# A graph transformer layer on one core: x loaded already turned, centred weights, four buffers, stores of the groups gathered ahead issued by SyncE, and the merge later in a step

**Profile.** The page is one execution under the profiler, slowest core; times in us unless marked ns, Lnnn a source line. Parts: engine busy times, 40 slices in busy tenths (PEclk is TensorE's granted clock), DMA queues, the critical chain, the costliest instruction groups (busy, mean ns, idle before and its releaser), DMA issues. The chain is left out here.

```text
span 3334.4 us, 77167 instructions
## 1 busy us (share of the span) xinstructions
PE 2924.4 (88%) x21485; PEld 2379.3 (71%) x21486; DVE 2617.4 (78%) x4677; ACT 1702.3 (51%) x5803; POOL 1631.7 (49%) x1757
## 2 busy tenths in 40 slices
PE   5998527888898898898898988988599999999999
PEld 3556426777777777777777777777478888888888
DVE  4567437889899899899998998998577777777775
ACT  3543114666666666666666666666443333333333
POOL 1477757777777777777777776776000000000000
PEclk8998768999999999999999999999799999999999
DMA  5466877777777777677777777776210100000000
GB/s 166 152 220 232 290 260 207 197 209 197 195 208 201 197 205 204 193 210 193 194 200 203 201 202 204 199 198 180 81 52 27 33 21 20 21 20 21 20 17 8
DMA packets 356692, 504.70 MB, mean 151 GB/s; under 512 B 155809, under 2 KB 258614, under 8 KB 348740
## 3 DMA queue, kind: packets, MB, share of 16 engines
q0 software_dynamic: 90336, 322.80, 33.5%
q1 hardware_dynamic: 266212, 180.12, 18.7%
HBM read 409.57 MB, written 93.12 MB: 151 GB/s over the span
## 5 line engine op out<-in xcount | busy, mean ns | idle before, releaser
L907 POOL DMA_INDIRECT gat<-scratch_table,idx x1376 | 1323.0, 961 | 497.1 <-issue 399.4
L1236 PE MATMUL ps_s<-msg,oh 128*128 128x272 f32 x4000 | 1012.5, 401 | 7.0 <-DVE msg L1093 7.0
L1236 PEld LDWEIGHTS ps_s<-msg,oh 128*128 128x128 f32 x4000 | 732.8, 191 | 140.4 <-DVE msg L1093 6.4
L1510 ACT ACTIVATE h<-ps_h,fsh,fsc 128x512 f32<-128x512 f32 (+1 forms) x416 | 290.8, 750 | 546.0 <-PE ps_h L1711 546.0
L970 ACT ACTIVATE acc<-acc,sc 128x33 f32<-128x33 f32 x2000 | 458.9, 340 | 208.0 <-DVE acc L1081 204.4
L1093 DVE TENSOR_TENSOR msg<-gat,ps_m 128x2048 f32<-128x2048 f32 x250 | 559.4, 2278 | 0.0
L1464 POOL DMA_DIRECT2D out<-y x12 | 9.1, 760 | 911.7 <-DVE y L1666 911.7
L961 ACT ACTIVATE tmp<-ps_s,sc 128x33 f32<-128x33 f32 x2000 | 384.5, 304 | 17.2
L950 ACT CAST oh<-ps_o 128x1024 f32<-128x1024 bf16 x250 | 259.3, 1037 | 184.9 <-PE ps_o L1176 180.9
L1553 DVE CAST h_hi<-h 128x1024 fp32r<-128x1024 f32 (+1 forms) x208 | 137.3, 660 | 239.4 <-ACT h L1510 239.3
L1213 PE MATMUL ps_e<-ident,e 128*16 128x128 f32 x1000 | 131.8, 275 | 198.5 <-DVE e L1045 198.5
(11 more groups left out here) (204 smaller groups left out, 5307.0 us busy)
## 6 DMA issues: line engine op xcount, KB each, us to landing
d16r<-scratch_dst SPq DMA_DIRECT2D x250, 256.0 KB
scratch_ahead<-stage POOLq DMA_DIRECT2D x30, 1152.0 KB, 5.7
gat<-scratch_ahead POOLq DMA_DIRECT2D x30, 1152.0 KB
scratch_acc<-acc SPq DMA_DIRECT2D x250, 136.0 KB
gat<-scratch_table,idx POOLq DMA_INDIRECT x1376
a<-in_a SPq DMA_DIRECT2D x250, 64.0 KB
scratch_table<-trow POOLq DMA_DIRECT2D x49, 144.0 KB, 2.3
am<-scratch_acc SPq DMA_DIRECT2D x12, 544.0 KB, 4.2
```

What stands on the lines that cost most here:

```text
L907: pool.indirect_dma_start(out=gat[:, s, c, :], out_offset=None, in_=scr["table_rows"], in_offset=bass.IndirectOffsetOnAxis(ap=idx[:, g * C ...
L1236: last = pe.matmul(ps_s[j][:, 0:SUMS], oh[:, s, j, c, :], msg[:, 2 * (s % 2) + j, c, :], start=(c == 0), stop=(c == C - 1), skip_group_che ...
L1510: act.activation(hid[:, m, 0:n * P], ps_h[2 * layer + m][:, 0:n * P], ACT.Relu, bias=sh[:, layer, x * KD + m:x * KD + m + 1], scale=sc[:, ...
```

**Timings so far.**

| | us |
|---|---|
| time, median of 3 runs | 3333.99 (3333.58 to 3334.73) |
| the profiled execution, time / span | 3336.03 / 3334.4 |
| gathers ahead (stage<-scratch_table), first and last start | 133.5 and 469.8 |
| last store of a group gathered ahead issued | 473.41 |
| first DMA issue of the edge stage (idx<-in_src) | 484.01 |
| first loads of GpSimd in the edge stage, after 15.47 us idle | 489.46 |
| the chain that ended last begins (xm<-scratch_xmix, expert stage) | 2386.53 |
| from 1000 to 1400 us: PE / DVE / ACT / POOL busy | 357.72 / 361.65 / 256.09 / 292.46 |
| gathers of the edge stage x1376: busy / idle before them for issue / all idle before them | 1323.0 / 399.4 / 497.1 |
| granted TensorE clock from 1000 to 1400 us | 1.00 |

**Task.**

```python
xn = _layernorm(x, axis=-1)
x = x + _L0_gnn_ref(xn, edge_attr_16, edge_attr_4, ..., src, dst) \
      + _L0_mix_ref(xn[None], ...)[0]
x = x + _L0_ffn_ref(_layernorm(x, axis=-1)[None], ...)[0]

def _layernorm(x, axis=-1, eps=1e-05):
    m = jnp.mean(x, axis=axis, keepdims=True)
    v = jnp.var(x, axis=axis, keepdims=True)
    return (x - m) / jnp.sqrt(v + eps)

# _L0_gnn_ref: H = 8 heads, D = 32, T = 4
feat_src = (feat @ W_n).reshape(N, H, D)
el = jnp.einsum('nhd,hdt->nht', feat_src, attn_l)
er = jnp.einsum('nhd,hdt->nht', feat_src, attn_r)
em = jnp.einsum('ef,hft->eht', e_pro, attn_m)
e = (left + right + em_e) / 3.0          # el[src], er[dst], em, each summed with mask over t
e = jnp.where(e > 0, e, NEG_SLOPE * e)
e_max = jax.ops.segment_max(e, dst, num_segments=N)
e_exp = jnp.exp(e - e_max[dst])
a = e_exp / jax.ops.segment_sum(e_exp, dst, num_segments=N)[dst]
rst = jax.ops.segment_sum(feat_src[src] * a[:, :, None], dst, num_segments=N)

# _L0_mix_ref: linear attention
q, k, v = jnp.split(x @ Wqkv, 3, axis=-1)
q = jax.nn.softmax(q, axis=-1) * SCALE ; k = jax.nn.softmax(k, axis=2)
context = jnp.einsum('bhnd,bhne->bhde', k, v)
out = jnp.einsum('bhde,bhnd->bhne', context, q) ... @ Wout, then a layer norm with gamma
```

**Patch.**

- x comes a second time from memory, already turned (`xT`), straight into the tile that the projections read. The mean is taken off by weights from which the mean of each column is subtracted once; the reciprocal standard deviation is multiplied in when the projections are copied out of PSUM. The normalized copy, its transposes on TensorE and their copies fall away.
- Four buffers in place of two for the table rows, for the reloaded x and for the output (which now shares the place of `kexp`); loops unrolled.
- SyncE in place of GpSimd stores the 30 groups gathered ahead: 16 before the output loop, 11 inside it, one after every fourth tile, and 3 behind it.
- The edge stage starts with an index load of 8 groups; the rest and `gvisit` come behind, and GpSimd waits for them at group 7.
- In a step of the edge stage `absent` and `group_maxima`, which read the sums of two steps before, come behind `over_terms`, `join` and `leak`.
- ScalarE issues half of the small weight loads; some semaphores are joined, in the expert stage too.

```diff
 PRE = 30
+EARLY = 16
 AHEAD = [0, 1] + [8 + i * (G - 8) // (PRE - 2) for i in range(PRE - 2)]
 XB = 4
+XC = 7
...
-            trow = early.enter_context(nc.sbuf_tensor("trow", [P, 2, ROW], F32))
+            trow = early.enter_context(nc.sbuf_tensor("trow", [P, XB, ROW], F32))
...
-        xre = sb("xre", [P, 2, D])
+        xre = sb("xre", [P, XB, D])
         mixo = sb("mixo", [P, 2, D])
-        mixf = sb("mixf", [P, 2, D])
         kexp = sb("kexp", [P, XB, D])
+        mixf = kexp
...
-        xn = sb("xn", [P, 2, D])
+        cen = sb("cen", [P, P])
+        rstd_x = sb("rstd_x", [P, NT])
...
                 if t >= XB:
-                    sp.wait_ge(xn_ok, t - XB + 1)
+                    sp.wait_ge(stats, t - XB + 1)
                 sp.dma_start(xin[:, t % XB, :], io["x"][t]).then_inc(x_in[t % XB], 16)
...
+            def load_xT(c):
+
+                if c >= 2:
+                    sp.wait_ge(xT_in[c % 2], 16 * (c // 2))
+                sp.dma_start(xq[:, c * XC:(c + 1) * XC, :], io["xT"][:, c * XC:(c + 1) * XC, :]).then_inc(xT_in[c % 2], 16)
+
+            def load_xs(first, last):
+                for t in range(first, last):
+                    load_x(t)
+                    if t % XC == XB and t // XC + 2 < NT // XC:
+                        load_xT(t // XC + 2)
...
-                for side, name in enumerate(("attn_l", "attn_r")):
-                    sp.dma_start(bd[rows, h // 4, HT * side + T * h:HT * side + T * h + T],
-                                 io[name][h]).then_inc(blocks_in, 16)
+                sp.dma_start(bd[rows, h // 4, T * h:T * h + T], io["attn_l"][h]).then_inc(weights_in, 16)
+            load_x(0)
+            load_xT(0)
             for t in range(1, XB):
                 load_x(t)
+            load_xT(1)
...
+            def store_ahead(i):
+                sp.wait_ge(staged[i % 2], 16 * C * (i // 2 + 1))
+                sp.dma_start(scr["ahead"][i], stage[:, i % 2, :, :].rearrange("p c n -> p (c n)")) \
+                    .then_inc(ahead_out[i % 2], 16)
+
+            for i in range(EARLY):
+                store_ahead(i)
...
             def reload(t, s):
-                if later(t):
-                    sp.wait_ge(mixf_ok, t - 1)
-                sp.dma_start(xre[:, s, :], io["x"][row_of(t), :, :].rearrange("a p n -> (a p) n")) \
-                    .then_inc(xre_in[s], 16)
+                if t >= XB:
+                    sp.wait_ge(mixf_ok, t - XB + 1)
+                sp.dma_start(xre[:, t % XB, :], io["x"][t]).then_inc(x_in[t % XB], 16)
 
             def store_mix(t, s):
                 sp.wait_ge(mixf_ok, t + 1)
-                sp.dma_start(scr["xmix"][row_of(t), :, :].rearrange("a p n -> (a p) n"),
-                             mixf[:, s, :]).then_inc(mix_out[s], 16)
-
-            tiles(sp, (reload, 0), (store_mix, 2))
+                sp.dma_start(scr["xmix"][t], mixf[:, t % XB, :]).then_inc(mix_out[t % XB], 16)
+
+            turns = dict(zip(range(6, NT, 4), range(EARLY, PRE)))
+            tiles(sp, (reload, 0), (store_mix, 3), unrolled=True, at={t: partial(store_ahead, i) for t, i in turns.items()})
+            for i in range(EARLY + len(turns), PRE):
+                store_ahead(i)
...
-                pool.dma_start(scr["table"][row_of(t), :, :].rearrange("a p n -> (a p) n"),
-                               trow[:, s, :]).then_inc(table_out[s], 16)
-
-            tiles(pool, (store_table, 0))
-            pool.wait_ge(pidx_in, 16)
-            pool.wait_ge(table_out[0], 16 * ((NT + 1) // 2))
-            pool.wait_ge(table_out[1], 16 * (NT // 2))
-
-            def store_ahead(i):
-                pool.wait_ge(staged[i % 2], 16 * C * (i // 2 + 1))
-                pool.dma_start(scr["ahead"][i], stage[:, i % 2, :, :].rearrange("p c n -> p (c n)")) \
-                    .then_inc(ahead_out[i % 2], 16)
...
-                    if c == C // 2 - 1 and i > 0:
-                        store_ahead(i - 1)
 
             for i in range(PRE):
                 gather_ahead(i)
-            store_ahead(PRE - 1)
-            pool.wait_ge(ahead_out[0], 16 * ((PRE + 1) // 2))
-            pool.wait_ge(ahead_out[1], 16 * (PRE // 2))
...
             def spread(t, s):
                 act.wait_ge(var_ok, t + 1)
-                act.activation(rstd[:, s, :], mv[:, s, 1:2], ACT.Sqrt, bias=eps[:, 0:1]).then_inc(std, 1)
-
-            def turn(t, s):
-
-                act.wait_ge(turn_ps, t + 1)
-                settle(act)
-                act.copy(flat(xq, t), ps_tr[s][:, :, :].rearrange("p k n -> p (k n)")).then_inc(turn_ok, 1)
+                act.activation(rstd_x[:, t:t + 1], mv[:, s, 1:2], ACT.Sqrt, bias=eps[:, 0:1]).then_inc(std, 1)
 
             def keep_row(t, s):
                 act.wait_ge(proj, t + 1)
-                if later(t):
-
-                    act.wait_ge(table_out[s], (t - s) * 8)
-                act.copy(trow[:, s, :], ps_ft[s][:, 0:ROW]).then_inc(trow_ok, 1)
-                act.copy(flat(er_f, t), ps_ft[s][:, ROW:ROW + HT]).then_inc(trow_ok, 1)
-
-            tiles(act, (spread, 0), (turn, 1), (keep_row, 2))
+                act.wait_ge(rstd_ok, t + 1)
+                if t >= XB:
+
+                    act.wait_ge(table_out[t % XB], 16 * (t // XB))
+                act.mul(trow[:, t % XB, :], ps_ft[s][:, 0:ROW], rstd_x[:, t:t + 1]).then_inc(trow_ok, 1)
+                act.mul(er_f[:, t, :], ps_ft[s][:, ROW:ROW + HT], rstd_x[:, t:t + 1]).then_inc(trow_ok, 1)
+
+            tiles(act, (spread, 0), (keep_row, 2), unrolled=True)
...
-                act.copy(flat(ktile, t), ps_qk[s][:, D:2 * D]).then_inc(kept, 1)
-                act.copy(flat(xq, t), ps_qk[s][:, 0:D]).then_inc(kept, 1)
-                act.copy(vtile[:, row_of(t), 0:D].rearrange("p a n -> p (a n)"), ps_v[s][:, 0:D]).then_inc(kept, 1)
+                act.mul(flat(ktile, t), ps_qk[s][:, D:2 * D], rstd_x[:, row_of(t)]).then_inc(kept, 1)
+                act.mul(flat(xq, t), ps_qk[s][:, 0:D], rstd_x[:, row_of(t)]).then_inc(kept, 1)
+                act.mul(vtile[:, row_of(t), 0:D].rearrange("p a n -> p (a n)"), ps_v[s][:, 0:D],
+                        rstd_x[:, row_of(t)]).then_inc(kept, 1)
...
             def norm(t, s):
                 dve.wait_ge(std, t + 1)
-                dve.reciprocal(rstd[:, s, :], rstd[:, s, :]).then_inc(rstd_ok, 1)
-                dve.wait_ge(rstd_ok, t + 1)
-                if later(t):
-                    dve.wait_ge(turn_ps, t - 1)
-                dve.tensor_scalar(xn[:, s, :], xin[:, t % XB, :], mv[:, s, 0:1], rstd[:, s, 0:1],
-                                  ALU.subtract, ALU.mult).then_inc(xn_ok, 1)
+                dve.reciprocal(rstd_x[:, t:t + 1], rstd_x[:, t:t + 1]).then_inc(rstd_ok, 1)
+
+            def center_weights():
+                dve.wait_ge(mean_ps, 1)
+                for k in range(KD):
+                    dve.tensor_tensor(wcat[:, k, :], wcat[:, k, :], ps_qk[1][:, 0:D + 2 * HT],
+                                      ALU.subtract).then_inc(centered, 1)
...
-            tiles(dve, (measure, 0), (norm, 1), unrolled=True, at={10: edge_tables, 24: visit_rows})
+            tiles(dve, (measure, 0), (norm, 1), unrolled=True,
+                  at={5: edge_tables, 20: visit_rows, 38: center_late}, start=center_weights)
...
-                if later(t):
-                    dve.wait_ge(mix_out[s], (t - s) * 8)
-                dve.wait_ge(xre_in[s], (t - s) * 8 + 16)
-                dve.scalar_tensor_tensor(mixf[:, s, :], mixo[:, s, :], rstd[:, s, 0:1], xre[:, s, :],
+                if t >= XB:
+                    dve.wait_ge(mix_out[t % XB], 16 * (t // XB))
+                dve.wait_ge(x_in[t % XB], 16 * (len(range(t % XB, NT, XB)) + t // XB + 1))
+                dve.scalar_tensor_tensor(mixf[:, t % XB, :], mixo[:, s, :], rstd[:, s, 0:1], xre[:, t % XB, :],
...
-            pe.wait_ge(ident_ok, 2)
-
-            def turn(t, s):
-                pe.wait_ge(xn_ok, t + 1)
-                if later(t):
-                    pe.wait_ge(turn_ok, t - 1)
-                for k in range(KD):
-                    last = pe.transpose(ps_tr[s][:, k, :], xn[:, s, k * P:k * P + P], ident[:, :])
-                last.then_inc(turn_ps, 1)
+            pe.wait_ge(made, READY)
+            for k in range(KD):
+                last = pe.matmul(ps_qk[1][:, 0:D + 2 * HT], cen[:, :], wcat[:, k, :], start=(k == 0), stop=(k == KD - 1))
+            last.then_inc(mean_ps, 1)
+            pe.wait_ge(centered, KD)
...
             def project(t, s):
-                pe.wait_ge(turn_ok, t + 1)
+                pe.wait_ge(xT_in[t // XC % 2], 16 * (t // XC // 2 + 1))
                 if later(t):
 
                     pe.wait_ge(trow_ok, (t - 1) * 2)
-                settle(pe)
...
+            tiles(pe, (project, 0), unrolled=True, at={14: count_visits, 36: mean_late})
+            pe.wait_ge(centered, 3 * KD)
...
-            sp.dma_start(idx[:, :], io["src"]).then_inc(idx_in, 16)
```

(120 more changed lines are left out.)

54 lines of the change are left out of this document (22 added, 32 removed).

**After the run.** Run time stayed within half a per cent, up by 0.34%.

| | before | after |
|---|---|---|
| time, median of 31 runs each, us | 3333.58 (3324.71 to 3339.97) | 3344.14 (3332.88 to 3359.26) |
| ratio, 95% interval | | 1.0034 (1.0025 to 1.0043) |
| span of the profiled execution, us | 3334.4 | 3335.5 |
| gathers ahead, first and last start, us | 133.5, 469.8 | 111.4, 438.3 |
| first scan of the edge stage, us | 516.6 | 477.4 |

A step is the time from one ps_e scan of VectorE to the next; all 125 starts were read from the trace's rows. Up to the first scan the kernel gained 516.6 - 477.4 = 39 us, about what was forecast for the node stage and the entry of the edge stage together. The edge stage took 124 x (15.15 - 14.80) = 44 us more where 85 us less were forecast. The profiled execution after is at the fast end of its 31 runs.

The account below looks back on a forecast made before the run. VectorE and TensorE, nearly always busy, were taken to bound the edge stage, and the gathers ahead with their last store the node stage. 3334 - 85 - 35 - 3 = 3211 us; predicted 3213 us, between 3180 and 3270.

Parts of the forecast that it names:

- the later merge: Edge stage, VectorE: lg, the acc join and both e go ahead of absn; 0.7 us x 120, about 85 us gained.
- Node stage and entry: Before the edge stage: about 35 us net from the node stage, about 3 us from the first gathers' shorter index wait.
- The table was ready: Node stage, first loop: less work and more buffers were to end it some 25 to 30 us earlier.
- moving their stores to SyncE: Node stage, gathers ahead: taking 30 stores of about 0.9 us from GpSimd was to give up to 27 us.
- a stall: Node stage: gathers wait until SyncE, after 16 groups, reaches its stores in the output loop; 20 us charged.
- The way from the last gather to the first scan: Entry of the edge stage: first gathers no longer wait for the whole index table, about 3 us.
- The output loop's waits: Node stage: waits for xmix stores, 68.1 us, were held to be off the path because the gathers end later.
- GpSimd's floor of 13.8 us: Edge stage: gathers' busy and issue time per step, below the 14.4 us expected for a step.
- Its mechanism: Edge stage: 1.46 us of work needing no sums covers absn's 0.93 us wait; TensorE's e, awaited 1.57 us, comes earlier.
- The adverse case that was named: VectorE's wait moves to gmax and maxima, SyncE's late stores hold gathers 60 us more: 3345 us; slower overall had 0.03.

**Why the prediction of 3213 us was wrong, and where it held.**

**The main cause of the measured 3344 us is the place of SyncE's loop in its program, which no line of the change is about.** It is 68 of the 131 us between forecast and result, and without it the change would have been a gain; the other 63 us are the later merge, which was to give 85 us and gave 22 when made alone.

Unrolling SyncE's node stage moved the loop of the edge stage from instruction 620 to 718. At the new place it is fetched again from memory in every round: 177 instruction packets from 520 to 2340 us in place of 41. In the first step of each round the second acc store then goes out 5.1 us after the first in place of 3.5, and the next steps inherit the delay. Loads of 1152 KB, one in some four steps, come upon the late stores and hold up their landing: the second store goes out 7.4 us after the first where one was issued just before, and 3.5 us where none was. VectorE, which needs the buffer back for the new maximum, waits: 88.5 us from 520 to 2340 us, in place of 3.6. Shown both ways: with nothing but 98 idle waits on SyncE, which put its loop at 718, the kernel before went from 3330.8 to 3376.1 us; with 158 of them, which put the loop at 876 = 620 + 256, the changed kernel went from 3344.1 to 3276.3 us. The changed kernel with the old order of the merge took 3336.9 us, again some 45 us more than before less the 39 us of the node stage, so the moved loop costs about 45 us with the old order of the merge and 68 with the new. That the large loads are the other half is shown by cutting them to an eighth in the changed kernel, which left rows out: 3261.9 us.

**Node stage and entry, forecast 38 us: right, in part because errors cancel.** The first scan of the edge stage came 39 us earlier. The table was ready 22 us earlier where 25 to 30 were forecast. The gathers took 9 us less, where moving their stores to SyncE was to give up to 27 us less 20 for a stall; the stall was 14.7 us. The way from the last gather to the first scan gave 8 us where 3 were forecast. The output loop's waits were indeed off the path; with four buffers they moved from its stores (68.1 us) to the load of x (41.7 us), and nothing came of it.

**Edge stage, forecast 85 us from 0.7 us in each of 120 steps: wrong.** It came out 44 us longer. The step of the argument that failed is that a step is as long as VectorE's work and its waits in an undisturbed step, with GpSimd's floor of 13.8 us as the only other limit. The wait of the new maximum for acc stores, and SyncE's chain behind it, were put at nothing.
- Its mechanism held. With the later merge alone in the kernel before, the median step fell from 14.74 to 14.21 us, 0.53 us where 0.7 was forecast; the wait for the sums (0.93 us in each step) vanished, and in one step of the kernel after TensorE waited 0.41 us for e in place of 1.57.
- But the kernel with the later merge alone gained 22 us only, since 17 steps became longer than 16 us, and VectorE's wait for acc stores rose from 3.6 to 48.4 us. SyncE's own step, one landed store and twelve loads, takes some 13.9 us (an estimate: 10.4 us, the least from the second store of a pair to the next store, and 3.5 us, the median from first to second). A step of 14.8 us leaves it 0.9 us to make up lost time, a step of 14.2 us only 0.3 us. The repeated fetch adds 1.6 us in one step of four, 0.4 us a step on average, which is more than the 0.3 us. That this small slack is the reason for the long steps fits these numbers and was not tested by a run of its own.
- How much of the 36.8 us of waiting for stores that are left with the loop in place could be removed was not tried to an end. With the first store of a pair issued ahead of the loads the changed kernel took 3337.6 us and waited 87.8 us: one landing and twelve loads follow each other in either order.
- The forecast took 15.15 us for the step of the kernel before, from the number of waits in a window; the starts of all scans give 14.80. The base was wrong by a third of a microsecond in each step; the gain of 0.7 us does not hang on it.

**The adverse case that was named, 3345 us, hit the time by luck.** It had the wait move to gmax and the maxima, which took 18.9 us over the stage, and SyncE's late stores of the gathered groups hold the gathers for 60 us, which was 14.7 us. The wait moved to the same instruction, the new maximum, but for its other operand: the buffer that a store had yet to leave. This row was in the trace of before, 3.6 us in 5 waits, and a forecast that shortens a step should have asked what the slack of each of its small waits was. No row of before could show the loop's place; it can only be counted in the two compiled programs, and the sign that it matters, the packets of the instruction queues, is in the trace after.

**TensorE's clock is not the cause.** In the kernel after it fell in stretches (1.00 is the level of 2.4 GHz; 0.55 is a stretch spent for the most part at 1.2). Around the step of 19.0 us that begins at 1020 us it was 0.85 and 0.80 at the start, 1.00 from 1025 to 1050 us, and 0.77 and 0.55 behind that. These are, for the kernel after (busy us and count of PE, PEld, DVE, ACT, POOL; clock; DMA share; GB/s):

```profile
1015.00:1020.00 5.00, 3.60 (x56) 2.94 (x56) 4.71 (x6) 4.08 (x19) 3.78 (x5) 0.85 0.67 153
1020.00:1025.00 5.00, 5.00 (x25) 4.01 (x24) 4.75 (x3) 2.58 (x10) 3.78 (x6) 0.80 0.92 222
...
1035.00:1040.00 5.00, 2.59 (x11) 2.20 (x12) 5.00 (x3) 4.86 (x23) 2.25 (x3) 1.00 0.60 151
...
1050.00:1055.00 5.00, 2.87 (x53) 2.43 (x49) 4.59 (x6) 3.96 (x19) 3.78 (x5) 0.77 0.63 157
1055.00:1060.00 5.00, 5.00 (x14) 3.76 (x13) 4.86 (x3) 2.02 (x9) 3.78 (x5) 0.55 0.81 235
```

The kernel before with its loop moved lost its 45 us with a mean clock of 1.00 from 1000 to 1400 us, the same as without. And the changed kernel with its loop put back in place gained its 68 us at a mean clock of 0.98 from 520 to 2340 us, the same as without. The matmuls of the sums took 411 ns in the mean in the changed kernel and 401 in the kernel before; what that adds to the stalls was not measured.

**What to carry to other kernels.**

When a kernel has a runtime loop that some engine goes through on or near the critical path, an edit anywhere ahead of it in that engine's program can move it to a place where it is fetched again in each round. Compare the packets of the instruction queues before and after a change that unrolls or shortens code: here a count that rose by some five for each round was the sign, and idle instructions ahead of the loop were the test and the cure. And a shorter step is only a gain as far as every other engine's chain fits into it with slack: add up that chain for each engine, SyncE's issues and landings too, read the small waits of the kernel before, and ask what each becomes.

**What the runs showed of the hardware that was not expected.**

- A loop of 298 instructions on SyncE showed no repeated fetch at instruction 620 and 876 (41 and 40 instruction packets in the stage, other engines' among them) and was fetched again in each of 29 rounds at 718 (177 packets). The packets on q14 have 8192 bytes, and there are some five more a round: three in the 9 us behind the branch, mostly 2 to 4 us apart, the others some 31 and 57 us behind it. That they are SyncE's is shown by the two runs in which only SyncE's program was changed. The Trainium skill, Runtime: NRT & Kernel Launch, section Instruction fetch mechanics, says that most engines hold 32 KiB of instructions, that the next block is fetched in sequence, and that a taken branch whose target isn't held forces a fetch before execution goes on. The trace agrees in kind: the same body is held or not by its place alone. The section gives blocks of 16 KiB; the packets on q14 have 8192 bytes here. Which boundary the loop crosses wasn't read from any run.
- 1.6 us more between two stores in one step of four, off VectorE's path, cost the kernel before 45 us in 125 steps; 36 of them stand in 24 waits for a store, and 20 of its 23 long steps have a load of 1152 KB in them or in the step before.
- The spread of the runs was wider with the loop moved: the kernel after ranged over 26 us in 31 runs, the kernel before over 15 us in 31, and the kernel before with its loop moved over 30 us in 4.
